# Replicated images sent through a DRAM buffer instead of straight from SBUF

## The edit

Every quarter is first written once to a DRAM buffer (`stage32` in float32, `stage16` in float16, with its neighbours' edge pixels already there from the quarter before). SyncE waits until that write is complete, and then issues one transfer per image that reads the quarter from DRAM, three or four times over, into the copies. The convolution of 3x3 has one transfer per image and quarter where it had three; the semaphores' counts follow.

```diff
+        stage32 = nc.dram_tensor("stage32", (P, H * XW1 + 2), F32, kind="Internal").ap()
+        stage16 = [nc.dram_tensor(f"stage16_{n}", (P, 4400), F16, kind="Internal").ap() for n in range(2)]
+        staged = [0]
+
+        def send(sp, to, src):
+
+            sp.dma_start(to, src).then_inc(sem("staged"), 16)
+            staged[0] += 16
+            sp.wait_ge(sem("staged"), staged[0])
...
                 sp.wait_ge(sem("ln_xn"), NCH * 2 + NCH // 4 * (q + 1))
+                new = slice(at + 2 if q else 0, end + 2)
+                send(sp, stage32[:, new], xn[:, new])
                 for b in range(B):
-                    for s in range(3):
-                        sp.dma_start(shifted1[b][s * C:(s + 1) * C, at:end], xn[b * C:(b + 1) * C, s + at:s + end]).then_inc(sem(f"rep{q}"), 16)
+                    one = stage32[b * C:(b + 1) * C, at:end]
+                    shifts = bass.AP(one.tensor, one.offset, [[1, 3], one.ap[0], one.ap[1]])
+                    sp.dma_start(shifted1[b][0:3 * C, at:end], shifts).then_inc(sem(f"rep{q}"), 16)
...
                 sp.wait_ge(sem("ln_xn"), NCH * 5 + NCH // 4 * (q + 1))
+                send(sp, stage32[:, at], xn[:, at])
                 for b in range(B):
-                    sp.dma_start(xrep[b][:, at], xn[b * C:(b + 1) * C, at].unsqueeze(1).to_broadcast([C, 4, S // 4])).then_inc(sem(f"rep{q}"), 16)
+                    sp.dma_start(xrep[b][:, at], stage32[b * C:(b + 1) * C, at].unsqueeze(1).to_broadcast([C, 4, S // 4])).then_inc(sem(f"rep{q}"), 16)
...
                 for i, n in ((0, "h_hi"), (1, "h_lo")):
                     sp.wait_ge(sem(n), NCH // 4 * (h + 1))
+                    new = slice(cuts[h] + NDX if h else 0, min(4400, cuts[h + 1] + NDX))
+                    send(sp, stage16[i][:, new], xp[i][:, new])
                     for b in range(B):
-                        one = xp[i][b * C:(b + 1) * C, at]
+                        one = stage16[i][b * C:(b + 1) * C, at]
                         shifts = bass.AP(one.tensor, one.offset, [one.ap[0], [1, NDX], one.ap[1]])
                         sp.dma_start(shifted3[i][b][:, at], shifts).then_inc(sem(f"{('rep', 'h_rep')[i]}{h}"), 16)
```

More of the change, by code:

```diff
@@ L819, in conv1_tensor @@
                 if j == 0 or j % 2:
-                    pe.wait_ge(sem(f"rep{min(3, (j + 1) // 2)}"), 3 * B * 16)
+                    pe.wait_ge(sem(f"rep{min(3, (j + 1) // 2)}"), B * 16)
                 if j >= 4:
@@ L1285, in top2_gpsimd @@
                 pool.wait_ge(sem("g_ge"), i + 1)
-                pool.wait_ge(sem(f"rep{4 * n // NZ}"), 4 * B * 16)
+                pool.wait_ge(sem(f"rep{4 * n // NZ}"), 2 * B * 16)
                 if n >= 8:
@@ L1357, in top2_vector @@
                     dve.wait_ge(sem("g_ga"), n + 1)
-                    dve.wait_ge(sem(f"rep{4 * n // NZ}"), 4 * B * 16)
+                    dve.wait_ge(sem(f"rep{4 * n // NZ}"), 2 * B * 16)
                     if n >= 8:
@@ L1468, in conv3_tensor @@
                     if (j == 0 or j % 2) and w is not w3l:
-                        pe.wait_ge(sem(f"{('rep', 'h_rep')[i]}{min(3, (j + 1) // 2)}"), (5 - 4 * i) * B * 16)
+                        pe.wait_ge(sem(f"{('rep', 'h_rep')[i]}{min(3, (j + 1) // 2)}"), (3 - 2 * i) * B * 16)
                     for n, dy in enumerate((3, 0, 1, 2, 4, 5, 6)):
```

## The program it belongs to

```python
# second mixer: one 3x3 kernel per image, from the image's mean
att = jax.nn.softmax(jax.nn.sigmoid(x.mean(axis=(2, 3)) @ ksm_w.T), axis=1)
agg = jnp.einsum('bk,koihwc->boihwc', att, dft_weight)
kernels = jnp.clip(jnp.fft.ifft2(agg[..., 0] + 1j * agg[..., 1], axes=(-2, -1), norm='ortho').real, -10.0, 10.0)
out = lax.conv_general_dilated(...)            # 3x3, padding 1, one group per image
...
# third feed-forward: two of eight experts per token
top_p, top_i = jax.lax.top_k(jax.nn.softmax(x @ router_w + router_b, axis=-1), 2)
expert_out = jnp.einsum('bnd,edc->bnec', x, expert_w) + expert_b
return jnp.einsum('bnk,bnkc->bnc', top_p / jnp.sum(top_p, -1, keepdims=True), gathered)
...
# fourth mixer: 7x7 kernel of nine scattered points, padding 3
out = jax.lax.conv_general_dilated(x, construct_kernel(weight, P), (1, 1), [(3, 3), (3, 3)])
```

## The kernel as it stood

| | |
|---|---|
| median of 3 runs | 727.54 us (726.79 to 730.09) |
| the profiled execution's own time | 733.66 us |
| span of its trace | 731.9 us |
| mean granted TensorE clock | 0.858 |
| TensorE busy | 557.6 us (76%) |
| VectorE busy | 429.0 us (59%) |
| ScalarE busy | 358.0 us (49%) |
| GpSimd busy | 341.8 us (47%) |
| DMA: bytes moved, mean rate | 40.45 MB, 55 GB/s |
| 514 to 524 us (copies of the experts): DMA share, rate | 0.95, 211 GB/s |
| 606 to 611 us (7x7 convolution): DMA share, rate, granted clock | 0.86, 215 GB/s, 0.66 |
| 611 to 616 us: DMA share, rate, granted clock | 0.91, 219 GB/s, 1.00 |
| first of the 40 slices of the span (loads from DRAM): rate | 363 GB/s |

### Its profile

One profiled execution on the slowest core, in us unless ns is written; L12 is line 12 of the kernel. 1 busy time (PEld: TensorE's weight loads), 2 busy tenths in 40 slices (PEclk: granted clock), 3 DMA queues, 4 the chain that ended last, 5 costly groups with the idle time before them and its releaser, 6 DMA issues.

```text
span 731.9 us, 12748 instructions
## 1 busy us (share of the span) xinstructions
PE 557.6 (76%) x5267; PEld 302.4 (41%) x5267; DVE 429.0 (59%) x668; ACT 358.0 (49%) x487; POOL 341.8 (47%) x230
## 2 busy tenths in 40 slices
PE   6389999999768558069765954798469999999855
PEld 3135666666533423013352534545212344554352
DVE  3857887878627663921767598344997640000764
ACT  4427887888646617214751677155224450003761
POOL 3526888888824157424315846060266741111410
PEclk9878999999979669579966996799579999999967
DMA  9900000000000005920000000008940079400002
GB/s 363 339 20 1 2 2 2 2 2 2 1 0 1 1 1 117 210 67 1 1 0 1 0 1 1 1 0 173 203 84 1 2 173 214 99 3 2 0 1 116
DMA packets 11432, 40.45 MB, mean 55 GB/s; under 512 B 1872, under 2 KB 1872, under 8 KB 10704
## 3 DMA queue, kind: packets, MB, share of 16 engines
q1 hardware_dynamic: 11376, 39.64, 20.6%
HBM read 13.97 MB, written 2.10 MB: 22 GB/s over the span
## 4 chain that ended last, share of the span: by engine, by line
PE 51%; DVE 22%; ACT 11%; issue 7%; POOL 7%; DMA 1%; SPq 0%; DVEq 0%; ACTq 0%; POOLq 0%
PE psum L1477 9%; PE psum L190 5%; PE psum L295 4%; PE psum L198 4%; ACT rs L221 3%; POOL arena L555 3%; POOL arena L562 3%; PE psum L828 3%; PE psum L331 3%; PE psum L322 2%; DVE xn L237 2%; PE psum L1236 2%; PE psum L578 2%; PE psum L1220 2%; DVE arena L904 2%
## 5 line engine op out<-in xcount | busy, mean ns | idle before, releaser
L237 DVE TENSOR_TENSOR xn<-psum,rs 128x512 f32<-128x512 f32 x56 | 38.7, 691 | 163.3 <-ACT rs L223 163.2
L1477 PE MATMUL psum<-arena,w_sb 128*32 128x512 f16 (+3 forms) x1232 | 73.8, 383 | 3.1 <-DMA arena<-dft_sb 2.2
L555 POOL TENSOR_TENSOR arena<-arena,small 128x1024 f32<-128x1024 f32 x32 | 60.9, 1904 | 30.0 <-DVE small L509 29.5
L562 POOL TENSOR_TENSOR arena<-arena 128x1024 f16<-128x1024 f32 x32 | 68.6, 2144 | 11.5 <-ACT arena L438 10.8
L215 ACT ACTIVATE sq<-psum 128x512 f32<-128x512 f32 x64 | 37.6, 588 | 66.0 <-PE psum L190 66.0
L190 PE MATMUL psum<-x_sb,ep 128*128 128x512 f32 x128 | 68.9, 632 | 0.0
L198 PE MATMUL psum<-sq,ep 128*128 128x512 f32 x128 | 66.5, 601 | 1.0 <-ACT sq L215 1.0
L1477 PEld LDWEIGHTS psum<-arena,w_sb 128*32 128x32 f16 x1232 | 37.5, 97 | 39.3 <-issue 3.7
L295 PE MATMUL psum<-xn,side 128*128 128x512 f32 x64 | 39.5, 711 | 14.4 <-DVE xn L237 10.7
L221 ACT ACTIVATE rs<-psum,ep 128x512 f32<-128x512 f32 x64 | 43.8, 684 | 12.4 <-PE psum L198 12.2
L679 POOL TENSOR_TENSOR arena<-xn,arena 128x512 f16<-128x512 f32 x24 | 27.8, 1158 | 45.6 <-DVE arena L712 45.6
(11 more groups left out here) (275 smaller groups left out, 1427.8 us busy)
## 6 DMA issues: line engine op xcount, KB each, us to landing
arena<-xn SPq DMA_DIRECT2D x16, 512.0 KB, 9.1
dft_sb<-in_dft SPq DMA_DIRECT2D x1, 4608.0 KB, 28.6
arena<-dft_sb SPq DMA_DIRECT2D x14, 268.0 KB, 5.2
arena<-xn SPq DMA_DIRECT2D x18, 130.0 KB, 2.4
w_sb<-in_w SPq DMA_DIRECT2D x9, 256.0 KB, 4.5
lp<-in_late SPq DMA_DIRECT2D x1, 2179.0 KB, 16.7
x_sb<-in_x SPq DMA_DIRECT2D x4, 512.0 KB, 5.8
arena<-in_rel SPq DMA_DIRECT2D x1, 2048.0 KB, 11.5
```

Of the source, the lines that this page charges most:

```text
L237: nc.vector.tensor_tensor(dst(j), src(bank[j % 4]), src(ch(rs, j % 4)), ALU.mult).then_inc(sem("ln_xn"), 1)
L555: nc.gpsimd.tensor_tensor(s, s, a_mx[:, 16 * (u % 4):16 * (u % 4) + 16].unsqueeze(2).to_broadcast([128, 16, N]), ALU.subtract).then_inc(se ...
L562: nc.gpsimd.tensor_tensor(plo[v % 2], pt[v % 2], phi[v % 2], ALU.subtract).then_inc(sem("a_pl"), 1)
L1477: mm = nc.tensor.matmul(bank[4 + j % 4][b * C:(b + 1) * C, first * W:last * W], w[:, (dy * 2 + a) * C:(dy * 2 + a + 1) * C], img[:, y + fi ...
```

## Timing with the edit

New time over old: 1.0875, so slower.

The changed kernel takes 790.65 us (790.42 to 795.01, 4 runs) against 727.5 us: 1.0875 times the time before, 95% interval 1.0829 to 1.0921. It is 63 us slower.

A forecast was written before the change was run, and what follows sets the result against it. The prediction took the 7x7 convolution as bound by TensorE except at chunk 1, which waits for the third batch. Three batches of 18.3 us land it within a microsecond of before: sum about zero, +0.5 us, so 728.0 us, between 723.5 and 734.

The forecast's parts named there:

- the 3x3 convolution would not notice: 3x3 convolution: starts when VectorE has made its weights, no idle time before it ends on a transfer; no effect on end time.
- some 10 us more for each quarter: 3x3 and experts' copies: even some 10 us more for a quarter would leave them early enough.
- the experts' stage would not notice: Experts' products: start when ScalarE has copied a gate, no idle time before them ends on a transfer; no effect on end time.
- the landing of the second quarter's high half: 7x7 convolution, before chunk 1: this third of eight batches sets the end, landing at 604.9, within a microsecond of before.
- Its term for a batch: 7x7 transfers: 2.2 us for the 268 KB store, about 0.5 us to issue, 3.4 us for the reads.
- 18.3: 7x7 transfers: three batches take 3 x (2.2 + 0.5 + 3.4) = 18.3 us, so the third lands at 604.9.
- The prediction's way to the slower side: 7x7 stage: DRAM reads no faster than SBUF's, 8 us a batch, chunk 1 at about 611, about 734 us; slower chance 0.3.
- The way to the faster side: 7x7 stage: reads overlap the next write, 2.24 us idle and clock fall go, about 723.5 us; faster chance 0.2.

## Review

### Why the prediction was wrong

The main cause of the loss is the shape of the 3x3 reads. The change replaced twelve transfers of 32 rows per quarter (a quarter of each image, two of its eight chunks of 512 pixels) by four whose slowest dimension is the 3 shifts, and such a transfer runs on three of the 16 DMA engines. With those reads cut back to 32 rows each, through the same DRAM buffer and with the same waits, the kernel took 734.52 us instead of 790.65, the share of the DMA engines rose from 0.21 to 0.82, and a quarter fell from 26 to 10.0 us. With as many transfers of as many bytes, but 3 shifts still slowest, it took 793.98 us and 26.5 us a quarter.

That they run on three engines shows in the single DMA packets that the trace records. From 300.09 to 325.40 us, while the four reads of the second quarter were in the queue, three data packets were in flight for 79% of the time; with reads of 32 rows it was 14 or more for 74% of a quarter's time (288.49 to 298.46). The 16 changed reads left 48 packets of 4 bytes, 3 for each read, and the 48 reads of 32 rows left 768, 16 for each. As the count stayed at three with four such reads in the queue, they shared the same three engines, one read behind another (the first quarter's four were complete at 283.4, 288.5, 293.7 and 298.8 us); so cutting them into more reads of the same shape did not help. The rates fit: loads from DRAM ran at 363 GB/s, 22.7 GB/s for each of 16, which makes 68 GB/s for three as an estimate; a quarter's 1.6 MB of reads (four of 390 KB) took 25.3 us from the first issue at 300.09 to the landing at 325.40, which is 63 GB/s. The Trainium skill, page "DMA: Bandwidth & Descriptors", section "Why a DMA increments its semaphore by 16 and not by 1", states that a transfer uses the largest number of engines up to 16 that divides the slowest dimension of both its patterns; for 3 shifts into 96 partitions that is 3, and for 32 rows into 32 partitions 16. The trace agrees: 3 and 16 are the packets counted above, and three of 16 engines would be a share of 0.19, where 0.21 was measured with the stores included.

Point by point:

- The prediction held that the 3x3 convolution would not notice, since it waited for VectorE alone and its copies could take some 10 us more for each quarter. This step failed. It gave the rewritten reads no time of their own, and their pattern, 3 shifts ahead of 32 rows, was not looked at: a quarter took 26 us, 18 us more than before. Nor was there room for 10 us in every quarter. The quarters follow one another, so delays add up, and in the kernel before the fourth quarter landed at 313.8 us for a chunk that started at 330.8: 17 us to spare, some 4 us for each quarter. With reads of 32 rows, 10.0 us a quarter instead of 7.6, the convolution indeed lost nothing. With the changed reads it waited 13.8, 18.5 and 21.0 us for three quarters, and TensorE, starved, ran its matmuls at 783 instead of 620 ns on average, 7.7 us more in all. That is 61 of the 67 us by which the two stretches that begin with the 3x3 and with the 7x7 transfers grew together.
- The prediction held that the experts' stage would not notice. It did not: 92.3 us in both traces.
- For the 7x7 stage the prediction named the right place, the landing of the second quarter's high half, the third batch (a batch is one store and the four reads that wait for it). Its term for a batch, 6.1 us with 2.2 us of it for the store, was mis-sized. The first store, with nothing ahead of it, did land in 2.1 us (636.99 to 639.07). But the next one, issued after four reads, landed behind them, 5.1 us after its issue (641.56 to 646.70), and SyncE issues nothing until then. So the queue ran dry between batches: from 645.5 to 648.0 us the DMA engines were busy for 0.05 of the time, from 653.5 to 656.0 us for 0.16. A batch took 7.6 us, chunk 1 started 24.1 us after the first store and not at 18.3, and the stretch lost 6.5 us. The prediction's way to the slower side, 8 us a batch and 734 us, met this loss by luck, since its reason was slow reads. With the stores issued one batch ahead, reads and stores ran at 308 GB/s together, against 204 to 216 GB/s for the copies from SBUF, and the stretch took 133.4 us. Before the change it took 136.8 us, but 134.8 us in the trace of a kernel that sent only the other two places' images through DRAM and kept these copies from SBUF, so a gain of 3.4 us is not shown.
- The way to the faster side, overlapped reads taking away the 2.24 us before chunk 1 and the drop of the clock, is what the kernel with the stores one batch ahead (and the 3x3 reads of 32 rows) shows: chunk 1 does not wait, and the granted clock is 1.00 from 589 to 624 us. In the time of that whole kernel (724.47 us, 0.993 to 1.0016 of before) it is not clear of the scatter.

### What to carry to other kernels

Look at the slowest dimension of both sides of every transfer, not only at its bytes: a leading dimension of 3 cost 61 us here, and cutting the same copy into one transfer per shift gave them back. A queue that is backed up (5.59 us to issue one store) beside a low DMA share (0.21) was the sign of it here, and the transfer that the chain of waits names may only be the one that stands behind the slow ones. If data goes through DRAM, issue the next store before the reads of the present one; else the next store lands only behind these reads, which made 7.6 us of a batch that otherwise took 3.7.

### What the runs showed of the hardware that was not expected

- A store's time to landing is that of the queue: 2.75 us alone, 4.5 us behind reads of 32 rows each, 21.1 us behind reads with 3 as slowest dimension, for about the same 520 KB.
- Copies from SBUF to SBUF, once under way, filled the DMA engines (share 0.88 to 0.94) at 204 to 216 GB/s, while reads from DRAM with rows of 2.1 KB, stores among them, reached 308 GB/s at a share of 0.89.
- A starved TensorE pays twice. Before chunk 1 of the 3x3 convolution it stood idle for 13.8 us; in the stretches of the waits the mean granted clock was 0.56 and 0.63, near the lower of the two levels (1.2 and 2.4 GHz), and the first matmuls after each wait took 1.07 us where later ones of the same size took 0.60.
